# A delta-rule recurrence moved from VectorE to TensorE, with the schedule of the whole layer rewritten

## The chip, the cores and the metric

The kernel runs on all 8 cores of one Trainium2 chip. Each core works alone on its own share: 2 of the 16 sequences, 512 tokens of 128 features each. Nothing is exchanged between cores. The metric is the time of one execution on the device, in microseconds (us), that of the slowest core. Engines are named as in the profile: PE is TensorE, DVE is VectorE, ACT is ScalarE, POOL is GpSimd, SP is SyncE.

## The reference, cut to what matters

One layer: a delta-rule attention with 16 heads of width 8, a gated feed-forward part, a layer norm, then a linear layer on inputs rounded to fp8, and a second layer norm.

```python
x = rmsnorm(hidden, ln1)
q, k = l2norm(silu(x @ Wq)), l2norm(silu(x @ Wk))      # per head of 8
v, beta = silu(x @ Wv), sigmoid(x @ Wb)
def step(Sm, inp):                                     # Sm: 8 x 8 for each head
    Sk = einsum('bhkv,bhk->bhv', Sm, ki)
    Sm = Sm + bi * ki[..., :, None] * (vi - Sk)[..., None, :]
    oi = einsum('bhkv,bhk->bhv', Sm, qi)
h = hidden + o @ Wo
y = rmsnorm(h, ln2)
h = h + silu(y @ Wg) * (y @ Wu) @ Wd
x = layernorm(hidden + h)
x = layernorm(x + to_fp8(x / s) * s @ W8 + bias)
```

The step over tokens is a true recurrence. Both kernels take it in chunks of 8 tokens. Inside a chunk a small triangular system is solved ahead of time, so that 64 chunk steps remain that must follow one another.

## The kernel before

Tokens lie in 8 tiles of 128 rows: 64 tokens of each of the two sequences. The tiles are grouped in six segments of 1, 1, 2, 2, 1 and 1 tiles (`SEG_TILES`, L51), and every stage works on a segment.

Ahead of the recurrence, ScalarE squares x (L571), VectorE makes the reciprocal roots with a seed and two corrections of small operations (`rsqrt`, L836), ScalarE scales x, TensorE transposes and projects it (L386), ScalarE applies Silu and Tanh (L593). SyncE then sends q, k, v and beta by small DMAs to a layout with one partition for each sequence, head and quarter of a segment (L330). There VectorE (segment 0) or GpSimd (the others) makes the scaled rows, the products of all pairs of keys in a chunk (L272) and the triangular solve (L280). A second round of DMAs repeats the rows in a layout in which a partition owns a head and two of the 8 value columns (L347); for segment 0 TensorE does this with selection matrices (L399, L408).

The recurrence is `scan` (L961), 64 chunks, all of it on VectorE with five operations each: the old state times the rows w (L989), a sum (L994), a copy of the old state (L996), the new parts (L1000), and a running sum along the chunk which gives all eight states of it (L1005):

```python
V.tensor_reduce(nu[:], w, AX_X, ALU.add).then_inc(scan_ok, 1)
...
V.tensor_tensor_scan(states[s % 2][:, n].rearrange("p g i -> p (g i)"), keep,
                     d[:].rearrange("p g i -> p (g i)"), 0.0, ALU.mult, ALU.add).then_inc(scan_ok, 1)
```

Between these five operations VectorE does one operation each of the other stages. Which, is set by a list written out by hand (`plan`, L1119), whose entries say from which chunk on a stage may begin; at most two stages run beside the scan. Read-outs (state times query) are done by GpSimd (L794) and partly by VectorE (L1009), and TensorE gathers them with selection matrices (L424). TensorE and ScalarE walk the remaining stages segment by segment in a fixed order: output projection (L442), transposed y, gate and up products (L462), down product (L475), the linear layer in three bf16 parts (L495). Every engine takes its instructions strictly in the order written, with semaphore waits between.

## Time and profile before

| what | value |
|---|---|
| median of 3 runs (lowest to highest) | 236.29 us (235.72 to 236.61) |
| the profiled execution's own time | 235.91 us |
| its span, slowest core | 234.4 us |
| spans of the 8 cores | 230.6 to 234.4 us |
| granted TensorE clock, mean of the slowest core | 0.647 of full |

The span runs from the first to the last instruction of the core; the 1.5 us by which the execution's time is longer lie around it. A page of the profile gives busy time by engine, then groups of instructions by source line. In such a group the number after "x" is the count, then come the total busy time, the mean of one in ns, and the idle time of the engine just before them with what ended it. Busy time of GpSimd and of TensorE is rougher than that of the others.

### The profile page before, as it was taken

Reading aid. Unit: us, or ns where it says so; the run is one execution under the profiler, and the core shown is the slowest. Engines: PE = TensorE matmul, PEld = TensorE weight load, DVE = VectorE, ACT = ScalarE, POOL = GpSimd, SP = SyncE. Lnnn points to the kernel's source line nnn. Section 1 sums busy time; section 2 is a strip of 40 time slices with the busy share of each in tenths; the row PEclk is TensorE's granted clock in tenths of the full one; section 3 lists DMA queues with packets and bytes.
Section 4 is the critical chain, followed back from the end, with each engine's and each line's share of the span. In section 5 each row is a group of like instructions: output and inputs, shape, how many; then the busy total and the mean of one; then the engine's idle time right before and its main releaser. Section 6 shows DMA issues by size and latency. Waiting matters only on the chain.

```text
span 234.4 us, 3267 instructions; the slowest of 8 cores (230.6 to 234.4 us)
## 1 busy us (share of the span) xinstructions
PE 101.8 (43%) x428; PEld 84.1 (36%) x428; DVE 189.0 (81%) x721; ACT 48.4 (21%) x162; POOL 114.6 (49%) x220
## 2 busy tenths in 40 slices
PE   0365747752000500942263053073675882386720
PEld 0244537742000400842153042051562672185610
DVE  2344994899989998999989988889788899946573
ACT  3445150242000001201120013021014112312410
POOL 0050487298859883045878577874334345300000
PEclk9999575555555555575555557559765599558975
DMA  4922203241018500830000600060000000000000
GB/s 97 310 88 48 67 23 92 52 108 34 0 24 155 144 16 20 181 92 0 4 0 6 141 14 0 4 136 8 0 13 0 0 4 22 1 0 0 24 15 12
DMA packets 14182, 11.45 MB, mean 49 GB/s; under 512 B 7536, under 2 KB 12656, under 8 KB 14160
## 3 DMA queue, kind: packets, MB, share of 16 engines
q1 hardware_dynamic: 12960, 10.24, 18.7%
q10 hardware_dynamic: 1008, 0.80, 1.1%
q14 instruction: 18, 0.15, 0.3%
q0 software_dynamic: 192, 0.20, 0.3%
q8 instruction: 4, 0.07, 0.1%
HBM read 2.64 MB, written 0.52 MB: 14 GB/s over the span
## 4 chain that ended last, share of the span: by engine, by line
DVE 45%; issue 27%; PE 14%; ACT 4%; SPq 3%; DMA 3%; DVEq 1%; ACTq 0%
DVE states L1005 9%; DVE dn L1000 6%; DVE ws L989 5%; PE bank L471 5%; DVE nu L994 5%; SPq L334 3%; DVE dn L996 3%; DMA xa<-x 2%; PE bank L435 2%; PE bank L482 2%; PE bank L440 1%; DVE osum L1025 1%; PE bank L383 1%; DVE own_qs L303 1%; DVE rows L291 1%
## 5 line engine op out<-in xcount | busy, mean ns | idle before, releaser
L1005 DVE TENSOR_TENSOR_SCAN states<-cs,dn 128x144 f32<-128x144 f32 x64 | 37.7, 588 | 3.9 <-issue 0.8
L303 POOL TENSOR_TENSOR qs<-states,kwq 128x256 f32<-128x256 f32 (+1 forms) x30 | 17.7, 611 | 35.4 <-DVE states L1005 35.4
L989 DVE TENSOR_TENSOR ws<-kwq,states 128x128 f32<-128x128 f32 x63 | 27.9, 443 | 4.4 <-DVE ws L957 1.1
L1000 DVE TENSOR_TENSOR dn<-nu,kwq 128x128 f32<-128x128 f32 x64 | 24.3, 380 | 0.1
L288 POOL TENSOR_TENSOR solve_tmp<-pair,rows 128x192 f32<-128x192 f32 (+10 forms) x35 | 21.1, 602 | 5.7 <-POOL pair L787 1.0
L291 POOL TENSOR_TENSOR rows<-rows,solve_tmp 128x192 f32<-128x192 f32 (+10 forms) x35 | 21.0, 599 | 5.0
L435 PE MATMUL bank<-osum,cs 128*128 128x64 f32 (+1 forms) x48 | 10.5, 394 | 24.9 <-DVE osum L1025 24.9
L994 DVE TENSOR_REDUCE nu<-ws 128x16 f32<-128x144 f32 x64 | 19.0, 297 | 2.2
L435 PEld LDWEIGHTS bank<-osum,cs 128*128 128x128 f32 x48 | 10.0, 308 | 25.5 <-issue 25.5
L803 POOL TENSOR_TENSOR qs<-qs 128x128 f32<-128x128 f32 (+2 forms) x30 | 15.4, 515 | 4.3
L482 PE MATMUL bank<-w2s,act 128*128 128x128 f32 x64 | 11.6, 335 | 13.6 <-DVE act L1040 13.6
L395 PE MATMUL bank<-xT,wqkvb 128*128 128x128 f32 (+1 forms) x48 | 15.4, 501 | 4.0 <-ACT xT L588 4.0
L471 PE MATMUL bank<-yT,wg 128*128 128x128 f32 (+1 forms) x48 | 15.1, 461 | 3.7 <-ACT yT L673 3.7
L996 DVE COPY dn<-states 128x16 f32<-128x16 f32 x63 | 15.6, 248 | 0.1
L482 PEld LDWEIGHTS bank<-w2s,act 128*128 128x128 f32 x64 | 10.4, 240 | 14.6 <-issue 14.3
L395 PEld LDWEIGHTS bank<-xT,wqkvb 128*128 128x128 f32 x48 | 12.2, 329 | 6.9 <-issue 5.8
L277 POOL TENSOR_TENSOR pprod<-rows 128x96 f32<-128x96 f32 (+10 forms) x35 | 13.9, 429 | 0.0
L471 PEld LDWEIGHTS bank<-yT,wg 128*128 128x128 f32 x48 | 11.2, 294 | 6.0 <-issue 5.1
L471 PE MATMUL bank<-yT,wu 128*128 128x128 f32 (+1 forms) x48 | 13.4, 422 | 0.0
L264 POOL TENSOR_TENSOR rows<-raw,rsb 128x128 f32<-128x128 f32 (+1 forms) x5 | 3.1, 620 | 19.3 <-DVE rsb L928 18.9
L383 PE MATMUL bank<-w1s,y 128*128 128x128 f32 x8 | 2.9, 419 | 21.0 <-ACT y L565 21.0
L440 PE MATMUL bank<-xa,w1s 128*128 128x128 f32 (+1 forms) x24 | 8.6, 452 | 7.6 <-ACT oT L657 6.5
(127 smaller groups left out, 266.2 us busy)
## 6 DMA issues: line engine op xcount, KB each, us to landing
kwq<-rows SPq DMA_DIRECT2D x8, 384.0 KB, 6.5
kwq<-rows SPq DMA_DIRECT2D x12, 192.0 KB, 3.6
raw<-qkvb SPq DMA_DIRECT2D x16, 64.0 KB, 2.3
w2s<-pack SPq DMA_DIRECT2D x1, 961.5 KB, 9.4
cs<-consts SPq DMA_DIRECT2D x1, 841.5 KB, 7.6
raw<-qkvb SPq DMA_DIRECT2D x26, 32.0 KB, 2.0
w1s<-pack ACTq DMA_DIRECT2D x1, 264.5 KB, 3.0
xa<-x SPq DMA_DIRECT2D x4, 64.0 KB, 3.6
```

The costliest lines, as they stand in the source:

```text
L288: k = did(tt(t, coef, r[:, :, :, j:j + 1].broadcast_to(shape), ALU.mult))
L291: added = tt(r[:, :, :, j + 1:], r[:, :, :, j + 1:], t, ALU.add)
L303: return tt(dst[:, :, v].rearrange("p k (c i) -> p c k i", i=C), st, qq, ALU.mult)
L395: last = mm(bank[:, i * w:(i + 1) * w], wqkvb[:, which, :], cols(xT[s % 2], s), start=True, stop=True)
L435: last = mm(dst, select[:, b, v, :], osum_of(s)[:, v].rearrange("p (m t) -> p m t", t=TT), start=(v == 0), stop=(v == V2 - 1))
L471: last = mm(bank[:, i * w:(i + 1) * w], weights[:, c * P:(c + 1) * P], cols(yT, s), start=True, stop=True)
L482: last = mm(ps_z[:, j * P:(j + 1) * P], act[:, half, at:at + P], wd[:, c, :], start=False, stop=(j == n - 1 and c == FC - 1))
L989: tt(w[:, :, :, 0:DK].rearrange("p i v k -> p v k i"), rows_w.unsqueeze(1).broadcast_to(shape), before.rearrange("p (v k) -> p v k", v=V2) ...
L994: V.tensor_reduce(nu[:], w, AX_X, ALU.add).then_inc(scan_ok, 1)
L996: V.tensor_copy(d[:, :, 0], before).then_inc(scan_ok, 1)
L1000: tt(d[:].rearrange("p (v k) i -> p v k i", v=V2)[:, :, :, 1:], nu[:].rearrange("p i v -> p v i").unsqueeze(2).broadcast_to(shape), rows_k ...
L1005: V.tensor_tensor_scan(states[s % 2][:, n].rearrange("p g i -> p (g i)"), keep, d[:].rearrange("p g i -> p (g i)"), 0.0, ALU.mult, ALU.add ...
```

## The change

The whole layout and order of the kernel are new; arithmetic for the layer is the same.

- Tokens in a tile now lie with chunk first: a tile is 8 chunks of 8 tokens of both sequences. There are five segments, of 1, 1, 2, 2 and 2 tiles. Features stay on partitions ("lanes"), so no DMA carries q, k and v to another layout. The pair products are made elementwise on lanes and summed over a head's 8 features by a product with a block matrix (`heads`) on TensorE.
- The recurrence holds the state as 128 x 64 numbers (`hist`): feature rows, and for both sequences 4 heads of 8 value columns. One chunk step (`chain`, `copy_delta`, `next_state`) is: TensorE places the chunk's u rows in PSUM by a product, adds the product of its w rows with the old state; ScalarE copies the two 32 x 32 blocks on the diagonal to `delta`; TensorE lays the old state in another PSUM bank by an identity product and adds the key rows times `delta`; VectorE multiplies the bank by a mask and writes the new `hist`.
- The key rows as stationary operand (`k4`) are filled by 16 DMAs for each segment, issued by SyncE.
- Read-outs are split. The part inside a chunk is made by GpSimd from the pairs of queries and keys (`apply_coefs`), the part from the old state by 16 small products a tile (`cross_terms`), which ScalarE gathers (`cross_copy`).
- The reciprocal roots for x, h and the two layer norms go to GpSimd as an addition and a power of -0.5 (`root`); the scaling of the later weights too. Every stage after the recurrence works on one tile at a time.
- The order on each engine comes from a table, `AT`, that gives each stage a place in units of chunk steps: instruction group n of the recurrence stands at n - 0.25 to n + 0.75, and `weave` merges all streams by that number. `GAP` spreads the parts of a stage; at 0.001 they stand in one block.

The diff, cut to its core:

```diff
-SEG_TILES = (1, 1, 2, 2, 1, 1)
+SEG_TILES = (1, 1, 2, 2, 2)
...
+AT = {
...
+    "pe_wo": (8.07, 16.71, 26.17, 35.67, 43.03, 51.96, 60.08, 150.95),
+    "pe_gu": (12.19, 20.12, 29.04, 39.21, 46.2, 55.17, 103.31, 224.12),
+    "act_y": (11.13, 18.93, 28.52, 37.55, 45.43, 54.44, 62.59, 144.32),
+    "pool_apply": (-18.05, 5.2, 17.75, 34.06, 73.26),
+    "pool_rooth": (8.02, 22.1, 31.89, 36.75, 71.15, 84.31, 102.95, 151.5),
+    "dve_solve": (-21.13, 1.07, 8.25, 23.34, 41.34),
...
+def weave(streams):
+    rows = list(streams)
+    while rows:
+        row = min(rows, key=lambda r: r[0])
+        if next(row[2], rows) is rows:
+            rows.remove(row)
+        else:
+            row[0] += row[1]
...
+            def keys_to_rows(s):
+                first, n = TILE0[s], SEG_TILES[s]
+                if s == 0:
+                    sp.wait_ge(k4_zero, 1)
+                sp.wait_ge(hat_ok, 2 * s + 1)
+                if first + n > K4_TILES:
+                    sp.wait_ge(state_ok, (first + n - K4_TILES) * TC)
+                slots = slice(first % K4_TILES, first % K4_TILES + n)
+                for c in range(PAIRS_OF_CHUNKS):
+                    for g in range(NG):
+                        own = slice(g * P // NG, (g + 1) * P // NG)
+                        sp.dma_start(k4[g:P:NG, slots, c, own],
+                                     hat_qk[s % 2][c * P // PAIRS_OF_CHUNKS:(c + 1) * P // PAIRS_OF_CHUNKS, 0:n, D + own.start:D + own.stop]
+                                     ).then_inc(k4_in[s], 16)
+                    yield
...
+            def chain(n):
+                m, c = n // TC, n % TC
+                s, q = SEG_OF[m], tile_in_seg(m) * QT + c * NB
+                rows = slice(c % 2 * P // 2, (c % 2 + 1) * P // 2)
+                nu = ps_nu[rows, 0:NB * GC]
+                wu = wu4_of(s)[:, :, q:q + NB].rearrange("p x b i g -> p x (b i g)")
+                if c == 0:
+                    pe.wait_ge(wu4_ok, s + 1)
+                if n >= 2:
+                    pe.wait_ge(delta0_ok, n - 1)
+                    pe.wait_ge(delta1_ok, n - 1)
+                placed = mm(nu, wu[:, 1], place, start=True, stop=(n == 0))
+                yield
+                pe.wait_ge(hist_ok, n + 1)
+                if n > 0:
+                    mm(nu, wu[:, 0], hist[:, n % HIST, :], start=False, stop=True).then_inc(nu_ok, 1)
+                    mm(ps_state[:, 0:NB * GC], ident, hist[:, n % HIST, :], start=True, stop=False)
+                else:
+                    placed.then_inc(nu_ok, 1)
+                yield
+                if c == 0 and m == TILE0[s]:
+                    pe.wait_ge(k4_in[s], 16 * NG * PAIRS_OF_CHUNKS)
+                pe.wait_ge(delta0_ok, n + 1)
+                pe.wait_ge(delta1_ok, n + 1)
+                mm(ps_state[:, 0:NB * GC], k4[rows, m % K4_TILES, c // 2, :], delta[rows, :],
+                   start=(n == 0),
+                   stop=True).then_inc(state_ok, 1)
+                yield
...
+            def cross_terms(m):
+                s, j = SEG_OF[m], tile_in_seg(m)
+                take("u")
+                released["u"] = ((oT_ok, m + 1),)
+                pe.wait_ge(q4_ok, s + 1)
+                dst = ps_u[0:GC, :].rearrange("p (g t) -> p g t", g=NG)
+                for c in range(TC):
+                    n = m * TC + c
+                    pe.wait_ge(hist_ok, n + 1)
+                    for b in range(NB):
+                        at = (c * NB + b) * C
+                        last = mm(dst[:, :, at:at + C], hist[:, n % HIST, b * GC:(b + 1) * GC],
+                                  q4_of(s)[:, j * QT + c * NB + b], start=True, stop=True)
+                        if c == TC - 1 and b == 1:
+                            last.then_inc(cross_ok, 1)
+                    yield
...
+            def spread_wu(s):
+                sc.wait_ge(solved, s + 1)
+                if s >= 2:
+                    sc.wait_ge(nu_ok, start_of(s - 1))
+                for g in range(NG):
+                    made = activation(wu4_of(s)[:, :, :, :, g].rearrange("p x q i -> p (x q) i"),
+                                      kinds_of(s, KB_K, V_K + 1).rearrange("p k q i -> p (k q) i"), ACT.Copy,
+                                      scale=group[:, g:g + 1])
+                    if g == NG - 1:
+                        made.then_inc(wu4_ok, 1)
+                    yield
...
+            def copy_delta(n):
+                row = n % TC % 2 * P // 2
+                sc.wait_ge(nu_ok, n + 1)
+                if n == 0:
+                    sc.wait_ge(delta_zero, 1)
+                if n >= 2:
+                    sc.wait_ge(state_ok, n - 1)
+                activation(delta[row:row + GI, 0:GC], ps_nu[row:row + GI, 0:GC], ACT.Copy).then_inc(delta0_ok, 1)
+                row += GI
+                activation(delta[row:row + GI, GC:], ps_nu[row:row + GI, GC:2 * GC], ACT.Copy).then_inc(delta1_ok, 1)
+                yield
...
+            def cross_copy(m):
+                sc.wait_ge(cross_ok, m + 1)
+                if m >= 1:
+                    sc.wait_ge(wo_ok, m)
+                for g in range(NG):
+                    rows = slice(g * GC, (g + 1) * GC)
+                    made = activation(oT[rows, :], ps_u[0:GC, g * P:(g + 1) * P], ACT.Copy)
+                    if g == NG - 1:
+                        made.then_inc(oT_ok, 1)
+                    yield
...
+            def root(dst, src, n, eps):
+                after(did(nc.gpsimd.tensor_scalar(src, src, eps, None, ALU.add)))
+                return tt(dst, src, minus_half[:, 0:1].broadcast_to([P, n]), ALU.pow)
...
+            def root_h(m):
+                pool.wait_ge(ssh_ok, m + 1)
+                if m >= 2:
+                    pool.wait_ge(y_ok, m - 1)
+                root(rsh[m % 2][:], ssh[m % 2][:], 1, RMS_EPS).then_inc(rsh_ok, 1)
+                yield
...
+            def apply_coefs(s):
+                pool.wait_ge(coef_q_ok, pieces_before[s + 1])
+                pool.wait_ge(solved, s + 1)
+                pool.wait_ge(prod_q_ok, s + 1)
+                n = seg_chunks(s)
+                rows, queries = kinds_of(s, KB_K, V_K + 1), kinds_of(s, Q_K, K_K + 1)
+                def product(j, x, dst):
+                    shape = [P, x.stop - x.start, n, C - j]
+                    return did(tt(dst, q_block(coef_q[s % 2], s, j).unsqueeze(1).broadcast_to(shape),
+                                  rows[:, x, :, j:j + 1].broadcast_to(shape), ALU.mult))
+                if s >= 1:
+                    pool.wait_ge(applied_ok, s)
+                product(0, slice(1, 2), queries[:, 1:2])
+                yield
+                k = product(0, slice(0, 1), applied_block(s, 0)[:, 0:1])
+                yield
+                for j in range(C):
+                    if j < C - 1:
+                        product(j + 1, slice(0, 2), applied_block(s, j + 1))
+                        yield
+                    after(k)
+                    x = slice(0, 1 if j == 0 else 2)
+                    added = tt(queries[:, x, :, j:], queries[:, x, :, j:], applied_block(s, j)[:, x], ALU.add)
+                    if j < C - 1:
+                        k = did(added)
+                    else:
+                        added.then_inc(applied_ok, 1)
+                    yield
...
-            def scan(s, n, beside):
...
-                tt(w[:, :, :, 0:DK].rearrange("p i v k -> p v k i"), rows_w.unsqueeze(1).broadcast_to(shape),
-                   before.rearrange("p (v k) -> p v k", v=V2).unsqueeze(3).broadcast_to(shape),
-                   ALU.mult).then_inc(scan_ok, 1)
-                next(beside, None)
-                dve.wait_ge(scan_ok, base + 1)
-                V.tensor_reduce(nu[:], w, AX_X, ALU.add).then_inc(scan_ok, 1)
-                d = dn[n % 2]
-                V.tensor_copy(d[:, :, 0], before).then_inc(scan_ok, 1)
-                next(beside, None)
-                dve.wait_ge(scan_ok, base + 2)
-                shape = [P, V2, DK, C]
-                tt(d[:].rearrange("p (v k) i -> p v k i", v=V2)[:, :, :, 1:],
-                   nu[:].rearrange("p i v -> p v i").unsqueeze(2).broadcast_to(shape),
-                   rows_kb.unsqueeze(1).broadcast_to(shape), ALU.mult).then_inc(scan_ok, 1)
-                next(beside, None)
-                dve.wait_ge(scan_ok, base + 4)
-                V.tensor_tensor_scan(states[s % 2][:, n].rearrange("p g i -> p (g i)"), keep,
...
+            def next_state(n):
+                dve.wait_ge(state_ok, n + 1)
+                if n + 1 >= HIST:
+                    dve.wait_ge(cross_ok, (n + 1 - HIST) // TC + 1)
+                tt(hist[:, (n + 1) % HIST, :], ps_state[:, 0:NB * GC], smask, ALU.mult).then_inc(hist_ok, 1)
+                yield
...
```

## Rows read from the trace of the kernel before

**Rows 1.** The page, its first line and part 1: busy time of each engine.

```profile
span 234.4 us, 3267 instructions; the slowest of 8 cores (230.6 to 234.4 us)
PE 101.8 (43%) x428; PEld 84.1 (36%) x428; DVE 189.0 (81%) x721; ACT 48.4 (21%) x162; POOL 114.6 (49%) x220
```

**Rows 2.** The page, part 5: line engine op tiles | busy, mean ns | idle before.

```profile
L1005 DVE TENSOR_TENSOR_SCAN states<-cs,dn 128x144 f32<-128x144 f32 x64 | 37.7, 588 | 3.9 <-issue 0.8
...
L989 DVE TENSOR_TENSOR ws<-kwq,states 128x128 f32<-128x128 f32 x63 | 27.9, 443 | 4.4 <-DVE ws L957 1.1
```

**Rows 3.** Timeline (start us, us, engine, line): recurrence begins, ends; last issue.

```profile
39.53 0.48 DVE L989 TENSOR_TENSOR ws<-kwq,zero_state 128x128 f32<-128x128 f32 x1 [3.05 <-ACT ws L648]
...
203.84 0.46 DVE L1005 TENSOR_TENSOR_SCAN states<-cs,dn 128x144 f32<-128x144 f32 x1
...
232.44 0.34 ACTq L701 DMA_DIRECT2D out<-yout  x1
```

**Rows 4.** The timeline at full clock: hops between ScalarE and TensorE.

```profile
214.98 0.37 ACT L565 ACTIVATE y<-bank,rsh 128x128 f32<-128x128 f32 x1 [2.03 <-DVE rsh L858]
...
215.46 0.14 PEld L383 LDWEIGHTS bank<-w1s,y 128*128 128x128 f32 x1 [0.67 <-issue]
...
215.49 0.30 PE L383 MATMUL bank<-w1s,y 128*128 128x128 f32 x1 [0.51 <-ACT y L565]
...
215.89 0.28 ACT L673 ACTIVATE yT<-bank 128x128 f32<-128x128 f32 x1 [0.54 <-PE bank L383]
```

**Rows 5.** Half clock: a lone product, a stream of 64, of 128 columns.

```profile
204.49 0.42 PE L383 MATMUL bank<-w1s,y 128*128 128x128 f32 x1
...
206.01 1.94 PE L435 MATMUL bank<-osum,cs 128*128 128x64 f32 x8 [1.10 <-DVE osum L1025]
...
207.75 1.17 PE L471 MATMUL bank<-yT,wg 128*128 128x128 f32 x4
```

**Rows 6.** The timeline, full clock: eight products of 128 columns.

```profile
213.92 1.06 PE L482 MATMUL bank<-w2s,act 128*128 128x128 f32 x8
```

**Rows 7.** The timeline, ScalarE out of PSUM, two operations in a row.

```profile
12.80 0.27 ACT L604 ACTIVATE qkvb<-bank 128x128 f32<-128x128 f32 x1
12.96 0.28 ACT L605 ACTIVATE qkvb<-bank 128x128 f32<-128x128 f32 x1
```

**Rows 8.** VectorE grouped with its shapes; one operation with a PSUM source.

```profile
L1040 DVE TENSOR_TENSOR act<-gate,bank 128x256 f32<-128x256 f32 x16 | 6.5, 408 | 4.2 <-PE bank L471 3.4 <-ACT gate L678 0.8
```

**Rows 9.** The windows: busy (count) per engine, then PEclk, DMA share, GB/s.

```profile
39.00:45.00 6.00, 6.00 (x30) 6.00 (x30) 4.98 (x22) 1.19 (x6) 1.25 (x4) 0.50 0.17 37
93.00:99.00 6.00, 5.48 (x25) 5.24 (x24) 5.59 (x22) 1.55 (x5) 0.00 (x0) 0.50 0.80 152
189.00:195.00 6.00, 4.38 (x38) 3.92 (x35) 5.86 (x27) 0.38 (x1) 2.47 (x7) 1.00 0.01 3
207.00:210.00 3.00, 3.00 (x16) 3.00 (x16) 0.60 (x3) 0.66 (x2) 0.00 (x0) 0.50 0.00 0
213.00:222.00 9.00, 6.38 (x52) 5.68 (x52) 6.22 (x38) 3.00 (x9) 0.00 (x0) 1.00 0.05 15
```

**Rows 10.** The timeline, GpSimd: seven products of 112 to 16 columns, two of 256.

```profile
28.00 2.19 POOL L277 TENSOR_TENSOR pprod<-rows 128x112 f32<-128x112 f32 x7
...
167.80 1.38 POOL L303 TENSOR_TENSOR qs<-states,kwq 128x256 f32<-128x256 f32 x2 [6.38 <-DVE states L1005]
```

**Rows 11.** The timeline, SyncE's issues of small transfers.

```profile
13.83 22.72 SPq L334 DMA_DIRECT2D raw<-qkvb  x22
```

**Rows 12.** The timeline: first square of x; dependent small VectorE operations.

```profile
3.81 0.31 ACT L574 ACTIVATE x_squares<-xa 128x128 bf16<-128x128 f32 x1 [0.74 <-DMA xa<-x]
...
5.14 0.17 DVE L842 TENSOR_SCALAR rsx<-x_x 128x2 int32<-128x2 int32 x1
5.42 0.16 DVE L845 TENSOR_TENSOR x_t<-rsx 128x2 f32<-128x2 f32 x1
```

More of the change, by code:

```diff
@@ new lines, in seg_tokens, with pieces, start_of, stage @@
+def seg_tokens(s):
+    return SEG_TILES[s] * P
+def seg_chunks(s):
+    return SEG_TILES[s] * QT
+def pieces(n):
+    return [(a, min(a + PIECE, n)) for a in range(0, n, PIECE)]
+def start_of(s):
+    return TC * TILE0[s]
+def stage(name, i, work, *args):
+    at = AT[name][i]
+    return [at, GAP.get(name, 0.0), work(*args)]
+def weave(streams):
[6 more added lines that the diff above has]
+            row[0] += row[1]
@@ L337, in build @@
+        bank_of = {}
+        pieces_before, a_pieces_before = ([sum(len(pieces(pairs * seg_chunks(i))) for i in range(s))
+                                           for s in range(NSEG + 1)] for pairs in (Q_PAIRS, A_PAIRS))
         block = ctx.enter_context(nc.Block())
@@ new lines, in x_and_h, with down @@
+            def x_and_h(m):
+                take("z")
+                released["z"] = ((w_ok, m + 1),)
+                pe.wait_ge(xh_ok, m + 1)
+                mm(ps_z[:, 0:D], ident, xh[m % 2][:], start=True, stop=False)
+                yield
+            def down(m):
+                pe.wait_ge(act_ok, m + 1)
+                for c in range(FC):
+                    last = mm(ps_z[:, 0:D], act[m % 2][:, c * P:(c + 1) * P], wd[:, c, :], start=False,
+                              stop=(c == FC - 1))
+                    if c == FC - 1:
+                        last.then_inc(wd_ok, 1)
+                    yield
@@ L1148, in _ @@
[L1148 to L1157 removed]
+            streams = [stage("dve_isc", 0, inverse_scale), stage("dve_rows", 0, first_rows),
+                       stage("dve_aprod", 0, first_products)]
```

1491 lines of the change are left out of this document (653 added, 838 removed).

## The prediction

> **What bounds the kernel now.** I read the page first, then the groups, then the timeline. VectorE is busy for 189.0 of 234.4 us, 81%, and no other engine passes 49% [rows 1]. The two costliest groups are two of the five operations of a chunk, 588 and 443 ns each, 64 and 63 times, with hardly any idle time ahead [rows 2]. The recurrence runs from 39.5 to 204.3 us [rows 3], 164.8 us for 64 chunks or 2.57 us a chunk, and VectorE does all other stages' small work between. So three parts stand one behind the other: 39.5 us before, 164.8 of recurrence, 30.1 behind it.
>
> **The change: one step of the new recurrence.** It goes round four engines' queues, so hops count. At the full clock ScalarE ends y at 215.35, the weight load starts at 215.46 and the product at 215.49, it ends at 215.79, ScalarE starts at 215.89 [rows 4]. That is 0.11 into TensorE, 0.03 to the product, 0.30 for a lone product of 128 columns, 0.10 out. At half clock the lone product takes 0.42 [rows 5]. The new ones stream 64 columns: I take off 0.06 at full and 0.12 at half clock (a column costs 1.03 and, in streams, about 2.1 ns, below), so 0.24 and 0.30.
> - State to nu in PSUM: 0.11 + 0.03 + product = 0.38 full, 0.44 half.
> - ScalarE: 0.10 hop, then two small copies. Two of 128 columns start 0.16 apart and last 0.28 [rows 7]; of 32 columns I take 0.22 and a start 0.10 later: 0.42. Bounds 0.35 and 0.54. The identity product lies under this.
> - TensorE again: hop, a second wait (estimate 0.06), product: 0.44 full, 0.50 half.
> - VectorE: 0.10 hop and one operation with a PSUM source. 256 columns take 0.408 [rows 8]; at about 1 ns a column, 64 would take 0.21; I take 0.25, so 0.35. This group's mean is no higher than one such operation, while L1005 and L989 have means above their shortest runs; I add nothing for GpSimd beside it.
>
> Sum 1.59 us full, 1.71 half; for the 8 steps of a tile 12.7 and 13.7. Five VectorE operations leave each step and one comes.
>
> **What else TensorE must do, in the same queue.** For each tile, in columns: x 128, projections 400, four transposes 512, key sums 448, query sums 576, cross terms 512, output 384, y 128, gate and up 1024, x and h 128, down 512, last layer some 250; 5,000 in all. Four products of 128 take 1.17 at half clock, of which the stream's step is 0.265, or 2.07 ns a column [rows 5]; eight at full take 1.06, 1.03 ns a column [rows 6]. So 10.3 us a tile at half clock and 5.2 at full. The engine rests in a step while ScalarE copies (0.3 left beside the identity product) and while VectorE masks (0.3 beside the next `placed`). Most of this work stands in blocks (`GAP` 0.001; gate and up are eight products in one place), and a block hides one rest only. With some twelve blocks a tile, and the cross and output products spread, I hide 5.1 at half and 3.3 at full. Left: 5.2 and 1.9 a tile. Bounds: all hidden (0), none hidden (10.3, 5.2).
>
> **Queues of the others.** ScalarE has per tile some 26 operations beside the copies, about 8 us by rows 7, in steps with 1.2 us free each, also in blocks (four for w and u of 256 columns, four for oT). VectorE has the solve (14 dependent operations), the gate product (512 columns, 0.7), statistics and rounding, about 8 us a tile. Each sometimes stands in front of a step: I take 0.25 us a step, 2.0 a tile (bounds 0 and 0.6 a step, the latter one 512-column operation met each time). So a tile costs 16.6 at full and 20.9 at half clock.
>
> **The clock.** In 39 to 45 us TensorE is busy 100% with products of 32 and 128 columns and stays at 0.50; at 93 to 99 and 207 to 210, with wider streams, too, and it is 1.00 only afterwards. At 189 to 195 it keeps 1.00 at 73% busy, at 213 to 222 at 71% [rows 9]. The new loop is small products with rests, and a burst every few steps: as in 39 to 45 for most of the time, with some full stretches behind bursts. I take a mean of 0.7, 0.4 of the way from half to full: 19.2 a tile, 153.6 for eight.
>
> A page of the Trainium skill speaks for more: "TensorE: Matmul & The Clock Gate", on the HAM clock gate, says that sustained activity releases the throttle and that only idling brings it back. By that rule the new loop, which never rests a microsecond, would run at the full clock all through; 39 to 45 us does not agree, 189 to 222 does.
>
> **GpSimd.** Seven products with 448 columns together take 2.19, two of 256 take 1.38 [rows 10]: an operation costs 0.185 + 1.98 ns a column. Per segment of two tiles: scaling 1,024 columns in 2 operations 2.4; key pairs 896 in 7, 3.1; query pairs 1,152 in 8, 3.8; `apply_coefs` 4,352 in 17, 11.8; 21.1 together. A segment of one tile 13.6, the first 10 (VectorE does part). Sum 87, later weights 4 and sums with the bias 4. Then 28 roots: an addition and a power, one waiting for the other. No row shows a power on GpSimd; below, two fixed parts and a wait, 0.5; above I allow 3.0; I take 1.0, nearer to what rows 10 cost. In all 123 us, 115 before. By its queue the first `root_h` is reached near 47 us, when the chain is at step 10 (y stands at 11.13), so the first steps can't go under 2.1 us; 19.2 / 8 = 2.4 is above it. Later it has to do 74 us until step 54, 1.8 a step. So GpSimd is close behind, and hidden.
>
> **Ahead of the recurrence.** The first square starts at 3.8 as now [rows 12]. Scaled weights, transposed x, projection, Silu, Tanh, square: to 8. A sum over heads and nine small dependent operations, 0.28 apart [rows 12]: 11.1. Two scalings 11.9; four transposes and a copy 13.5; seven pair products 15.5; group sum behind other work 17.3; 14 dependent solve operations at 0.48: 24; four spreads 25.8. The 16 key DMAs run beside it: SyncE's issues take up to 22.72 for 22, 1.0 each [rows 11], mostly waits; at 0.6 they end at 21.5, landed by 23.5. At 1.0 each it would be 30. I take 26, bounds 24 and 31. 13.5 us saved, since no DMA stands in the path of the rows.
>
> **Behind it.** One tile instead of a segment's rest: cross terms 1.2, output, gate and up, down, last layer 4.0 at 0.7 clock, ScalarE nine stages 4.1, VectorE 3.3, three roots 3.0, some 24 hops of 0.11 2.6, store issued by SyncE 0.4 and 2.0 from the last issue to the end (232.44 to 234.4 [rows 3]): 20.6, and 1.4 for tile 6 in front: 22. Bounds 19 and 28.
>
> **Sum.** 26 + 153.6 + 22 = 201.6 span, and 1.5 around it (235.9 - 234.4) = 203. The profiled execution is 0.4 under the median, so I say 204.
>
> **The rivals.**
> 1. The clock stays full. 8 x 16.6 = 133; total 26 + 133 + 22 + 1.5 = 182. For: rows 9 at 73%; against: 39 to 45.
> 2. GpSimd sets the pace, if a root costs 3 us: root_h at 55, 102 us more until step 54, 2.44 a step, and 6 more at the end: 26 + 156 + 28 + 1.5 = 212. For: 24 roots in its queue between long products; against: they are one element wide.
> 3. Slower: nothing hides. A block of TensorE's queue waits for its own producer at the moment in which the chain is ready, and at half clock the loop is chain plus all blocks: 13.7 + 10.3 = 24.0 a tile, 192; total 241.5. For: 12 blocks a tile in strict order behind three engines; clock 0.50 for most of before. Against: the places in `AT` are a step behind their producers. It decides from 23.3 us a tile: (235.9 - 49.5) / 8.
> 4. The step doesn't do what it says, because the k4 DMAs of a segment come late and every segment start waits: SyncE's queue holds a store in front of the last 16 issues. Bounded at 10 us once, inside the range.
>
> **Chances.** Forecast, with its own range 190 to 220: 0.44. Rival 1: 0.19. Rival 2: 0.08. Rival 3: 0.20. Other mishaps and rival 4: 0.09, half of them slower. So faster 0.75, same (within 0.5%, about what this kernel's runs can tell from no change) 0.03, slower 0.22. The range 178 to 238 holds rivals 1 and 2 and leaves most of rival 3 outside.
>
> **What would show it.** VectorE's busy share falls under 65%; the masks stand 2.2 to 2.6 us apart on average, and in steps with no block 1.6 to 1.75. First mask near 27 us, last near 180. Gaps of the chain lie at gate and up, query sums and projections. Granted clock 0.6 to 0.8 in the loop. Wrong would be: free steps over 2.0 (hops mis-sized), ScalarE waiting for `root_h` (rival 2), a root over 2 us, blocks longer than their columns say, first mask after 32 us.

## The result and the profile after

The changed kernel takes 267.85 us (median of 4 runs, 264.47 to 270.25) against 236.17 for the kernel before in the same runs. A kernel's executions come in a fast and a slower state, and the ratio, 1.125 (95% interval 1.115 to 1.135), as well as every difference to the kernel after below goes by fast ones alone, here two of four with a median of 265.8 us. The change makes the kernel slower by 29.6 us; I had said 204. The profiled execution took 264.47 us.

The page after, its first line, part 1 and the head of part 4 (the chain that ended last, as shares of the span); they answer to [rows 1]:

```profile
span 262.9 us, 4942 instructions; the slowest of 8 cores (259.2 to 262.9 us)
PE 226.3 (86%) x1174; PEld 167.0 (64%) x1174; DVE 90.3 (34%) x307; ACT 109.9 (42%) x350; POOL 115.5 (44%) x239
PE 73%; ACT 9%; DVE 7%; issue 6%; DMA 2%; DVEq 0%; POOL 0%; ACTq 0%; SPq 0%; POOLq 0%
```

VectorE went from 81% to 34%, as the change says. TensorE went from 43% to 86%, and the chain is 73% TensorE. The groups of the new step, with shapes, answer to [rows 2]:

```profile
L442 PE MATMUL ps_state<-hist,w1s 128*128 128x64 f32 x126 | 36.3, 382 | 0.0
L450 PE MATMUL ps_state<-delta,k 64*128 64x64 f32 x128 | 36.1, 375 | 5.6 <-ACT delta L666 3.8
L437 PE MATMUL ps_nu<-cs,wu 128*64 128x64 f32 x128 | 26.1, 298 | 0.7 <-ACT wu L623 0.7
L441 PE MATMUL ps_nu<-hist,wu 128*64 128x64 f32 x126 | 24.4, 288 | 1.4 <-DVE hist L1001 0.7
L499 PE MATMUL ps_g<-yT,wg 128*128 128x128 f32 x64 | 14.3, 396 | 0.0
L1001 DVE TENSOR_TENSOR hist<-ps_state,cs 128x64 f32<-128x64 f32 x63 | 14.2, 225 | 114.2 <-PE ps_state L450 113.8 <-issue 0.3
L664 ACT ACTIVATE delta<-ps_nu 32x32 f32<-32x32 f32 x64 | 12.0, 187 | 77.7 <-PE ps_nu L441 77.2 <-PE ps_nu L437 0.2
```

Here is what I had missed. The code issues one product at L450 in each of 64 steps, and the trace has 128 records; L442 has 126 for 63; L499 has 64 for 8 tiles of 4. **Every fp32 product is two records** (a transpose, also in fp32, is one: L490 has 8 records for 8 tiles). The 63 masks wait 113.8 us for L450 and the 64 copies 77.2 for L441: both engines stand idle while TensorE goes on. The windows (busy us and count by engine: PE, PEld, DVE, ACT, POOL; then PEclk) show it over the loop (the 1.00 of the first row is a label that the durations contradict, see below):

```profile
30.00:50.00 20.00, 18.95 (x82) 13.59 (x80) 8.52 (x28) 7.58 (x27) 16.16 (x35) 1.00 0.06 9
90.00:110.00 20.00, 19.91 (x109) 15.20 (x109) 5.29 (x17) 8.59 (x29) 7.67 (x19) 0.75 0.02 3
190.00:210.00 20.00, 19.62 (x85) 15.34 (x85) 4.41 (x16) 6.58 (x27) 5.28 (x13) 0.50 0.02 5
sum 200.00, PE 191.12 PEld 143.61 DVE 65.91 ACT 89.71 POOL 93.34; mean PE 19.11 PEld 14.36 DVE 6.59 ACT 8.97 POOL 9.33
```

TensorE is busy for 191 of the 200 us from 30 to 230. Busy isn't the same as full: the records of a block overlap, each lasts about 0.42 us at the half rate and the next starts 0.21 behind it. A step without a block in it, from the timeline (start us, us):

```profile
36.64 0.23 DVE L1001 TENSOR_TENSOR hist<-ps_state,cs 128x64 f32<-128x64 f32 x1 [0.57 <-PE ps_state L450]
...
37.01 0.45 PE L441 MATMUL ps_nu<-hist,wu 128*64 128x64 f32 x2
...
37.38 0.69 PE L442 MATMUL ps_state<-hist,w1s 128*128 128x64 f32 x2
...
37.60 0.19 ACT L664 ACTIVATE delta<-ps_nu 32x32 f32<-32x32 f32 x1 [1.87 <-PE ps_nu L441]
37.82 0.19 ACT L666 ACTIVATE delta<-ps_nu 32x32 f32<-32x32 f32 x1
...
38.15 0.65 PE L450 MATMUL ps_state<-delta,k 64*128 64x64 f32 x2
...
38.91 0.23 DVE L1001 TENSOR_TENSOR hist<-ps_state,cs 128x64 f32<-128x64 f32 x1 [0.77 <-PE ps_state L450]
```

It is 2.27 us (36.64 to 38.91), all at the half rate; the shortest at the full rate is 1.88. And a block that stands between the identity product and L450 in another step:

```profile
153.44 0.69 PE L442 MATMUL ps_state<-hist,w1s 128*128 128x64 f32 x2
153.92 2.02 PE L499 MATMUL ps_g<-yT,wg 128*128 128x128 f32 x8
155.73 1.91 PE L506 MATMUL ps_u<-yT,wu 128*128 128x128 f32 x8
...
157.01 0.63 PE L506 MATMUL ps_u<-yT,wu 128*128 128x128 f32 x2
...
157.58 0.69 PE L450 MATMUL ps_state<-delta,k 64*128 64x64 f32 x2
```

(The row at 157.01 is the last two of the eight records at 155.73: six records in 1.28 us, 0.213 each.) Gate and up are eight products in sixteen records, 3.7 us in which ScalarE's copies were long done. I had priced them at 1,024 columns x 2.07 ns = 2.1.

### The profile page after: what moved, and what is told of

The parts are those of the page before. It is cut to its first block, busy times and chain, and to the rows that moved or that the text cites. A ratio compares the mean times of both kernels' runs of the same rounds, so it can differ in the third digit from the quotient of the medians.

```text
span 262.9 us, 4942 instructions; the slowest of 8 cores (259.2 to 262.9 us)
## 1 busy us (share of the span) xinstructions
PE 226.3 (86%) x1174; PEld 167.0 (64%) x1174; DVE 90.3 (34%) x307; ACT 109.9 (42%) x350; POOL 115.5 (44%) x239
## 4 chain that ended last, share of the span: by engine, by line
PE 73%; ACT 9%; DVE 7%; issue 6%; DMA 2%; DVEq 0%; POOL 0%; ACTq 0%; SPq 0%; POOLq 0%
PE ps_state L450 12%; PE ps_state L442 11%; PE ps_nu L437 7%; PE ps_nu L441 6%; PE ps_u L466 5%; ACT wu L623 5%; PE ps_g L499 4%; PE ps_pre L423 4%; PE ps_u L506 4%; PE ps_pre L393 3%; PE ps_z L521 3%; PE ps_pre L415 3%; PE ps_pre L401 2%; PE ps_h L481 2%; DMA xa<-x 2%
## 5 line engine op out<-in xcount | busy, mean ns | idle before, releaser
L1001 DVE TENSOR_TENSOR hist<-ps_state,cs 128x64 f32<-128x64 f32 x63 | 14.2, 225 | 114.2 <-PE ps_state L450 113.8
L664 ACT ACTIVATE delta<-ps_nu 32x32 f32<-32x32 f32 x64 | 12.0, 187 | 77.7 <-PE ps_nu L441 77.2
L450 PE MATMUL ps_state<-delta,k 64*128 64x64 f32 x128 | 36.1, 375 | 5.6 <-ACT delta L666 3.8
L450 PEld LDWEIGHTS ps_state<-delta,k 64*128 64x128 f32 x128 | 26.3, 255 | 18.0 <-issue 16.5
L442 PE MATMUL ps_state<-hist,w1s 128*128 128x64 f32 x126 | 36.3, 382 | 0.0
L771 POOL TENSOR_SCALAR mv<-mv 128x1 f32<-128x1 f32 x16 | 3.7, 231 | 62.5 <-DVE mv L1025 62.5
L442 PEld LDWEIGHTS ps_state<-hist,w1s 128*128 128x128 f32 x126 | 25.9, 256 | 6.0
L437 PE MATMUL ps_nu<-cs,wu 128*64 128x64 f32 x128 | 26.1, 298 | 0.7 <-ACT wu L623 0.7
L441 PE MATMUL ps_nu<-hist,wu 128*64 128x64 f32 x126 | 24.4, 288 | 1.4 <-DVE hist L1001 0.7
L871 POOL TENSOR_TENSOR lanes<-lanes,applied 128x128 f32<-128x128 f32 (+10 forms) x40 | 24.8, 620 | 0.6
L856 POOL TENSOR_TENSOR applied<-coef_q,lanes 128x128 f32<-128x128 f32 (+10 forms) x40 | 23.4, 591 | 0.0
L437 PEld LDWEIGHTS ps_nu<-cs,wu 128*64 128x64 f32 x128 | 15.6, 173 | 9.3 <-issue 5.1
L466 PE MATMUL ps_u<-q,hist 128*32 128x32 f32 x256 | 19.8, 214 | 0.7 <-ACT q L651 0.6
L441 PEld LDWEIGHTS ps_nu<-hist,wu 128*64 128x64 f32 x126 | 16.1, 180 | 6.3 <-issue 4.6
L623 ACT ACTIVATE wu<-lanes,cs 128x512 f32<-128x512 f32 (+1 forms) x20 | 17.3, 1007 | 0.6 <-DVE lanes L989 0.4
L466 PEld LDWEIGHTS ps_u<-q,hist 128*32 128x32 f32 x256 | 13.7, 123 | 5.4 <-issue 1.2
L499 PE MATMUL ps_g<-yT,wg 128*128 128x128 f32 x64 | 14.3, 396 | 0.0
## 6 DMA issues: line engine op xcount, KB each, us to landing
w1s<-pack ACTq DMA_DIRECT2D x1, 264.5 KB, 3.5
```

The lines of the kernel that those rows point to most:

```text
L437: placed = mm(nu, wu[:, 1], place, start=True, stop=(n == 0))
L441: mm(nu, wu[:, 0], hist[:, n % HIST, :], start=False, stop=True).then_inc(nu_ok, 1)
L442: mm(ps_state[:, 0:NB * GC], ident, hist[:, n % HIST, :], start=True, stop=False)
L450: mm(ps_state[:, 0:NB * GC], k4[rows, m % K4_TILES, c // 2, :], delta[rows, :], start=(n == 0), stop=True).then_inc(state_ok, 1)
L466: last = mm(dst[:, :, at:at + C], hist[:, n % HIST, b * GC:(b + 1) * GC], q4_of(s)[:, j * QT + c * NB + b], start=True, stop=True)
L499: last = mm(ps_g[:, c * P:(c + 1) * P], wg[:, c * P:(c + 1) * P], yT[m % 2][:], start=True, stop=True)
```

## The experiments

The interval behind each time is that of its ratio to the kernel before in the same runs. The kernel after's own interval is 2.4 us to either side, so differences to it of 3 us say nothing.

**e2_double_gate_up**: gate and up computed twice over, eight more fp32 products a tile.

```
-                for c in range(FC):
+                for c in range(2 * FC):
+                    at = slice(c % FC * P, (c % FC + 1) * P)
...
```

> Every gate and up product is made twice (the second overwrites the first), 8 products of 128 columns more a tile, nothing else. Theory A, TensorE's strict queue sets the pace because each fp32 product is two MATMUL records: 8 more products are 2.1 us a tile at the fast rate and 3.9 at the slow one, so 17 to 31 us more in all. Rival B, the hops of the recurrence's chain set the pace and background work hides in TensorE's rests: under 5 us more. Rival C, GpSimd sets the pace: no change.

277.16 us, ratio 1.174 (1.170 to 1.178), 11 above the kernel after. More work on TensorE costs time, more than rivals B and C allowed and less than the least of theory A, 17: all three missed. The timeline shows one place where it went: the second half of the longer block ran faster than the first.

```profile
159.82 3.73 PE L500 MATMUL ps_g<-yT,wg 128*128 128x128 f32 x16
163.34 2.27 PE L508 MATMUL ps_u<-yT,wu 128*128 128x128 f32 x16
```

Sixteen records in 3.73, then sixteen in 2.27: the rate changed inside the block. Here a part of what was added was paid for by the clock; over 60 to 240 us the granted clock is the same as in the kernel after, 0.71 on both profiled cores, so this doesn't account for all that theory A expected and didn't come.

**e3_bf16_gate_up**: gate and up weights and the transposed y in bf16, so those 64 products are single records.

```
+        ..., sb("wg", [P, F], BF16), sb("wu", [P, F], BF16)
+        ..., two("yT", [P, P], BF16)
```

> wg, wu and the transposed y are bf16, so that a gate or up product is one MATMUL record in place of two; output differs by rounding. Theory A: the 8 products of a tile go from 3.9 to about 1.4 us at the slow rate (2.1 to 0.8 fast), 10 to 20 us less in all. Rival B (hops) and rival C (GpSimd): no change, within 2 us.

267.4 us, ratio 1.124 (1.119 to 1.129): no change against the kernel after. Theory A missed, and B and C had said just this, for reasons that other runs exclude (e5 and e7). The two groups fell from 27.2 us to 9.2, but TensorE's busy time fell by 1.4 only, since the other products grew:

```profile
L442 PE MATMUL ps_state<-hist,w1s 128*128 128x64 f32 x126 | 38.6, 404 | 0.0
```

The mean of one such record is a gauge of the clock that needs no label: it is 0.299 in the stretch 214 to 222 of the kernel after (full rate), 0.449 in a run at half rate from end to end (below), 0.382 over the kernel after. That puts 45% of these records at the full rate after ((449 - 382) / 150), and 30% in e3: an estimate. The windows agree with it; first the kernel after, then e3:

```profile
60.00:240.00 180.00, 171.80 (x973) 132.27 (x973) 56.35 (x197) 78.95 (x251) 73.19 (x140) 0.71 0.02 5
...
60.00:240.00 180.00, 171.07 (x878) 126.35 (x878) 56.22 (x193) 78.18 (x249) 71.78 (x137) 0.62 0.02 5
```

The granted clock falls from 0.71 to 0.62 (0.71 to 0.73 and 0.62 to 0.65 over the eight cores). What was saved was given back by the clock; no run holds the clock still to show that this is the whole of it.

**e4_two_vector_ops**: the identity product undone; the new state is masked and then added to the old one by VectorE.

```
-                    mm(ps_state[:, 0:NB * GC], ident, hist[:, n % HIST, :], start=True, stop=False)
...
+                tt(change[n % 2][:], ps_state[:, 0:NB * GC], smask, ALU.mult).then_inc(change_ok, 1)
+                dve.wait_ge(change_ok, n + 1)
+                tt(hist[:, (n + 1) % HIST, :], hist[:, n % HIST, :], change[n % 2][:], ALU.add).then_inc(hist_ok, 1)
```

> The identity product is undone: TensorE makes only the key product, VectorE masks it and then adds it to the old state, two operations a step. Theory A: 0.4 to 0.69 us of TensorE's time leave each step (25 to 44 us in all), of which the part under ScalarE's copies was hidden, and VectorE's addition and its wait put about 0.35 on each step (22 us): between 15 us less and 10 more, and TensorE's busy time 35 us lower. Rival B (hops set the pace): the full 20 to 22 us more.

275.34 us, ratio 1.166 (1.161 to 1.171), 9.6 above the kernel after, at the upper edge of theory A and well under rival B's 20. TensorE's busy share falls to 78% (11 us less, where I expected 35) and the second VectorE operation, 313 ns, joins the step. TensorE now waits 18.5 us for ScalarE's copies, 3.8 before. The identity product is worth its place: it costs less than the operation that it saves. So the length of the step counts even with less work on TensorE; a part can be the clock, as L441's records take 302 ns on the mean for 288.

**e5_no_power**: GpSimd's power becomes a multiplication, so norms come out as other numbers; its work is 11 us shorter.

```
-                return tt(dst, src, minus_half[:, 0:1].broadcast_to([P, n]), ALU.pow)
+                return tt(dst, src, minus_half[:, 0:1].broadcast_to([P, n]), ALU.mult)
```

> The power of GpSimd's roots is left out: a multiplication of the same shape stands in its place, so norms are wrong. Theory A: no change but for the tail, where three roots stand in a row, at most 2 us less. Rival C, GpSimd's queue sets the pace: 10 us or more less.

269.39 us, ratio 1.142 (1.136 to 1.148); not faster than the kernel after. In the profiled execution seven cores span 257.8 to 259.9 us and one, at a lower clock, 268.6, which makes the time. GpSimd doesn't set the pace. Its two operations of a root in the kernel after, with the wait that it stood in for the second group:

```profile
L772 POOL TENSOR_TENSOR rsl<-mv,minus_half 128x1 f32<-128x1 f32 x16 | 9.1, 568 | 2.4
...
L771 POOL TENSOR_SCALAR mv<-mv 128x1 f32<-128x1 f32 x16 | 3.7, 231 | 62.5 <-DVE mv L1025 62.5
```

0.23 + 0.57 us, and 62.5 us of waiting for others.

**e6_spread**: the gate, up and down products spaced out in TensorE's written order.

```
-    "pe_gu": 0.001, "pe_z": 0.001, "pe_down": 0.001, ...
+    "pe_gu": 0.1, "pe_z": 0.001, "pe_down": 0.13, ...
```

> Only the order on TensorE changes: the four gate and the four up products are spaced 0.1 step apart in the written order and the down products 0.13 step, so that each block is cut by the chain's products instead of standing in front of them. Theory A (the blocks of 3 to 4 us stand in the way of the chain; what the chain leaves free is then not filled): the long gaps between masks, 5.4 to 6.4 us in the kernel after, fall to 3.5 or less, the time falls by 5 to 12 us, to 256-263. Theory C (TensorE is full at the rate that its clock grants, so order is worth little): the gaps fall but their neighbours grow, 265-272. A granted clock lower than 0.71 beside an unchanged time would say that the clock took back what the order gave.

281.58 us, ratio 1.189 (1.186 to 1.192), 15.6 above the kernel after: both theories missed. The masks' wait for L450 fell from 113.8 to 97.6 us, but ScalarE's for L441 rose from 77.2 to 86.1, and the gaps between masks did not shrink: the longest is 8.1 us for 6.4, the mean 3.41 for 3.15. Single products in the place of blocks took longer (the down records 384 ns each for 324, those of L442 399 for 382), and TensorE was busy 243.9 us for the same 1174 records. How much of the 15.6 is the clock and how much the later gate and down stages isn't settled.

**e7_bf16_chain**: the chain's four products read the upper halves of their fp32 operands as bf16, which rounds the recurrence's numbers toward zero.

```
+            def high(ap):
+                if ap.dtype != F32:
+                    return ap
+                ap = ap.bitcast(BF16)
+                return ap[..., 1::2] if False else ap[tuple([slice(None)] * (len(ap.shape) - 1) + [slice(1, None, 2)])]
...
+            def mm_half(dst, a, b, **kw):
+                return real_mm(dst, high(a), high(b), **kw)
...
-                    mm(nu, wu[:, 0], hist[:, n % HIST, :], start=False, stop=True).then_inc(nu_ok, 1)
+                    mm_half(nu, wu[:, 0], hist[:, n % HIST, :], start=False, stop=True).then_inc(nu_ok, 1)
```

> The chain's four products a step read the upper halves of their fp32 operands as bf16 (the recurrence is then rounded down; nothing else changes), so that each is one record instead of two; the background stays in fp32. 250 records of TensorE go. Theory A (the second record of each product, in the chain itself, is what my sum left out): a step at half rate falls from 2.27 to about 1.8 us, 64 x 0.45 = 29 us less at most, 20 to 29: 239-248. Theory C (what is freed on TensorE is given back by a lower clock, as when gate and up were made bf16): 260-270, with a granted clock below 0.70 and products of the background that take longer. Theory B (hops and other engines' queues bound it): 262-270 with the clock unchanged.

230.04 us, ratio 0.971 (0.969 to 0.974): 36 less than the kernel after, more than theory A allowed (29 at most), and faster than the kernel before. The page has 254 records fewer and 53 us less of busy TensorE:

```profile
PE 173.0 (76%) x920; PEld 115.6 (51%) x920; DVE 93.8 (41%) x307; ACT 109.4 (48%) x350; POOL 117.3 (51%) x239
```

**e8_bf16_all**: all fp32 products so, the background's too.

> Every fp32 product, of the chain and of the background, reads the upper halves of its operands as bf16 (one record each, numbers coarser); the transposes and the fp8 linear stage are untouched. This is the kernel that my forecast in effect priced: one record a product. Theory A (the records were the failed term, the rest of the sum stands): 204 plus what the prologue and tail showed beyond it (5 and 9 us) = 218, range 205-228, even with the clock at half in most places (a step 1.7 to 1.9 us). Theory C (the clock takes back the saving): 245 or more. Theory B (hops and waits of other engines): 235-250 with TensorE idle more than 40%.

202.46 us, ratio 0.855 (0.853 to 0.856), 63 less than the kernel after: below even theory A's 205 to 228, and far from C and B. Its numbers are coarser: what e8 to e12 return lies 2.1 to 2.3% off the reference, so they are kernels to measure with, not to use. Its page and the same step from its timeline:

```profile
PE 110.7 (55%) x627; PEld 62.9 (31%) x627; DVE 94.0 (47%) x307; ACT 109.2 (54%) x350; POOL 117.9 (59%) x239
```

```profile
48.63 0.21 DVE L1011 TENSOR_TENSOR hist<-ps_state,cs 128x64 f32<-128x64 f32 x1
...
48.99 0.23 PE L378 MATMUL ps_nu<-hist,wu 128*64 128x64 bf16 x1 [0.68 <-DVE hist L1011]
...
49.38 0.19 ACT L674 ACTIVATE delta<-ps_nu 32x32 f32<-32x32 f32 x1 [0.71 <-PE ps_nu L378]
49.59 0.19 ACT L676 ACTIVATE delta<-ps_nu 32x32 f32<-32x32 f32 x1
...
49.92 0.21 PE L378 MATMUL ps_state<-delta,k 64*128 64x64 bf16 x1 [0.42 <-ACT delta L676]
...
50.24 0.22 DVE L1011 TENSOR_TENSOR hist<-ps_state,cs 128x64 f32<-128x64 f32 x1
```

1.61 us against 2.27: 0.22 less in L441's place, 0.44 less in L450's, the hops and ScalarE's copies the same to 0.03. Its gate and up blocks:

```profile
95.56 0.58 PE L378 MATMUL ps_g<-yT,wg 128*128 128x128 bf16 x4 [0.21 <-ACT yT L711]
95.94 0.63 PE L378 MATMUL ps_u<-yT,wu 128*128 128x128 bf16 x4
...
96.16 0.41 PE L378 MATMUL ps_u<-yT,wu 128*128 128x128 bf16 x2
```

From the start of the four gate products to the start of the four up products, right behind them, it is 0.38 us here (95.56 to 95.94) and 1.81 in the kernel after (153.92 to 155.73), both at the half rate. That overstates the ratio somewhat, as the first record of a block stands out of step. Inside the blocks one record follows another after 0.107 us here (the last two of the up products start at 96.16, 0.21 behind the first) and after 0.213 in fp32. So a product of 128 columns takes 0.107 us in bf16 and 0.427 in fp32, four times as much, not twice: two records, and each twice as long. The weight load of a record is shorter too, 0.105 us on the mean for 0.256 in the identity product of the chain. These runs take both away together and don't tell them apart.

**e9_bf16_background**: the reverse, the chain in fp32 and the background read as bf16.

> The complement of the chain's run: every product of the background reads the upper halves of its operands (one record each), the chain's four products a step stay in fp32 with two records each. With 268 for both in fp32, 230 for the chain alone in bf16 and 202 for both, the two savings are 38 and 28 us if they add up. Theory A (both streams share TensorE, so each record taken away counts about alike; the background has 12.4 products a step's tile share less): 240, range 232-247. Theory C (the saving of the background is given back by the clock while the chain's fp32 products keep TensorE near its limit): 255-268, with products of the chain slower than 390 ns. It also tells whether the gain of the chain's run came from the step itself: then this one is near 268 minus what the blocks of TensorE cost, 245.

236.06 us, ratio 0.999 (0.997 to 1.001), as theory A said. So 36 us for the chain and 30 for the background, 66 by themselves and 63 together: the two add up nearly. And this run was at half rate from end to end: its lone transposes take 444 to 447 ns, its shortest steps 2.22 to 2.28 us as the one shown of the kernel after, and

```profile
L452 PE MATMUL ps_state<-hist,w1s 128*128 128x64 f32 x126 | 43.5, 449 | 0.0
```

It is 30 us faster than the kernel after, although that one has 45% of these records at the full rate. The clock alone is not the cause.

**e10_before_bf16**: the kernel before with all its fp32 products read as bf16.

> The kernel before with the same reading of all its fp32 products (upper halves, one record each); its recurrence is on VectorE and GpSimd and stays in fp32. It is the other half of the comparison: does the change pay once products are single records? If VectorE and GpSimd bound it, as the profile of before read, the time moves by the few places where a TensorE block stands on the path: 228-236. If TensorE's blocks at its ends (prologue 39 us, tail 32 us) counted for much, 220-228. Against 202 for the changed kernel in the same reading, either says that the change would pay and that the second record is what turned it.

227.67 us, ratio 0.964 (0.961 to 0.966), on the border of the two expectations. VectorE stays at 84% of the span:

```profile
PE 38.8 (17%) x238; PEld 22.4 (10%) x238; DVE 189.2 (84%) x721; ACT 46.8 (21%) x162; POOL 114.3 (51%) x220
```

With bf16 products on both sides the change brings 227.7 to 202.5, ratio 0.887 (0.8548 / 0.9638; 0.883 to 0.891 from the ends of the two intervals); with fp32 products it brings 236.2 to 265.8. So the price of an fp32 product turns the sign of the move. That these two kernels are only for measuring leaves it open whether a usable kernel can have the whole gain; e7 and e13 have a part of it.

**e11_bf16_most**: as e8, but the input projection and the identity products of x, h and the biased activations stay in full width.

> A version meant to be faster than both: the chain and most of the background (key and query sums, cross terms, output projection, gate, up, down) read upper halves, the input projection and the three identity products that carry x, h and the biased activations in full width stay in fp32. Between 230 (chain alone) and 202 (all): of the 28 us between them it keeps the share of the records it takes, some 480 of 542: 205-212 if records count, 215-228 if the clock gives part back.

207.44 us, ratio 0.879 (0.877 to 0.881), inside the 205 to 212 that I gave if records count.

**e12_bf16_all_filled**: e8 with four more identity products a step in TensorE's rest.

```
+                    for _ in range(4):
+                        mm_half(ps_state[:, 0:NB * GC], ident, hist[:, n % HIST, :], start=True, stop=True)
```

> The kernel with every product in one record, and four more identity products a step (the same old state into the same bank, ahead of the one that counts), in the time in which TensorE waits for ScalarE's copies. They are to raise TensorE's share of busy time without a longer chain. In the run without them the granted clock is 1.00 in every row, but a 128-column transpose takes 0.43-0.44 us, which is the price at half rate. Theory D (that run was at half rate from end to end, and more work in the same time gets the full rate): transposes fall to about 0.27 us in parts, rows of the clock move off 1.00, and the time stays or falls: 190-203. Theory E (the fill only adds columns; 4 x 64 columns at half rate are 0.21 us, hidden up to the 0.3-0.5 us wait): 202-210 and transposes stay at 0.43 us.

203.23 us, ratio 0.860 (0.857 to 0.863): theory E. 252 more records, 12 us more busy time, 0.8 us more in all: what falls into a rest is free. But for one stretch the rate stayed at half: the lone transposes took 446 ns on the mean. On this core it rose from 125.3 to 128.7 us, where TensorE had but two products to do, 0.19 us each for 0.23 ahead. The page's clock says 1.00 for all the time up to there and 0.50 behind it, though the durations on both sides are those of the half rate:

```profile
PEclk9999999999999999999999999755555555555555
```

**e13_chain_gate_up**: e7 and e3 together, the chain read as bf16 and gate and up held in bf16.

> The chain's run (230) with the gate and up weights and the transposed y held in bf16 besides (rounded when they are written), as in the run that made gate and up alone single records and gained nothing. Theory A (records count wherever they stand, once the clock's share is the same): 64 of the 293 background records that lie between 230 and 202 go, each of 128 columns, 0.11 us a column block at half rate: 64 x 0.11 = 7 us, 221-226. Theory C (the clock takes it back again, as it did with the chain in fp32): 228-232 and a granted clock lower than in the chain's run, 0.69 to 0.77.

222.79 us, ratio 0.945 (0.943 to 0.947). The edit that gave nothing with the fp32 chain gives 7.3 us here (6.2 by the ratios), as 64 records should. It is 13.1 us faster than the kernel before and keeps fp32 in all other products; it does so by coarser numbers in the recurrence, not by the change as it stands.

A variant that lets PSUM carry the state over the steps, with no identity product, wasn't tried.

## Why the prediction was wrong, step by step

**The step that failed: TensorE's prices, one record taken for one product.** [rows 5] has "x4" and "x8" beside TensorE's blocks, [rows 6] "x8". I read them as four, eight and eight products; they are two, four and four. The counts of the kernel before give it away: L482 issues 32 products in all (four for each of 8 tiles) and has 64 records, while the 8 transposes of y at L383 have 8. The only lone product that I used, L383, is a transpose, and that is one record even in fp32, so the two readings seemed to agree.

```profile
L482 PE MATMUL bank<-w2s,act 128*128 128x128 f32 x64 | 11.6, 335 | 13.6 <-DVE act L1040 13.6
...
L383 PE MATMUL bank<-w1s,y 128*128 128x128 f32 x8 | 2.9, 419 | 21.0 <-ACT y L565 21.0
```

A record itself I had priced somewhat high, 0.265 us where 0.213 was measured; the count outweighs that. From this came
- the stream. I had 2.07 and 1.03 ns a column. By the blocks of the kernel after (starts of gate and up 1.81 us apart at 153.92, 0.95 at 67.80, for 512 columns each, the start of the block included) it is 3.54 at half and 1.86 at full rate, 1.7 and 1.8 times as much. Some 4,100 of the 5,000 columns a tile are of this kind, the rest transposes and bf16: about 16 us a tile at half and 9 at full, where I had 10.3 and 5.2.
- the chain's lone products. 0.45 and 0.65 at half rate where I had 0.30; 0.30 and 0.40 to 0.43 at full where I had 0.24.
- the rests. I hid 3.3 to 5.1 us a tile beside an identity product that now lasts 0.69 itself.

A step came to 2.27 at half rate and 1.88 at the shortest, against 1.71 and 1.59. A tile came to 25.2 us (masks 3.15 apart on the mean) against 19.2. A step without a block still goes at the pace of its latency: 2.27 is the sum of mask, products, copies and hops in the step shown, while from one start to the next in a row of work the chain's four products hold TensorE for 0.27, 0.35, 0.48 and 0.61 us at half rate (146.81, 147.08, 153.44, 157.58), 1.71 a step or 13.7 a tile. Eight such steps are 18.2; the blocks make the rest of the 25.2. With the background TensorE has about 30 us of work a tile at half rate, and by the same reading of 213 to 218 (0.20, 0.23, 0.37, 0.34: 9.1 a tile) about 18 at full: estimates, and 25.2 lies between them, as the loop ran at the full rate for a part of the time only. So TensorE's work sets the time of a tile and the latency that of a free step. Less work on TensorE helped by 36 and 30 us (e7, e9), and a longer step cost 9.6 in spite of less such work (e4).

**Rival 3** named the place and the direction: TensorE's blocks in front of a ready chain, 24.0 us a tile, 241.5 us, decided from 23.3 a tile. Its unit price was as wrong as the forecast's; with the measured ones it would have said 18.2 + 16 = 34 a tile, and much was hidden or ran faster than that. I had given it 0.20.

**Where the profiled 264.5 came from**, against the sum of 203: prologue 30.9 for 26, loop 200.6 (30.9 to 231.5) for 153.6, tail 31.4 for 22. In the prologue the first pair products start at 17.62, where I had 13.5, so small operations ahead were already 4 us late; the group sum is 1.83 us, 0.53 in e8; and four spreads end it:

```profile
20.70 1.83 PE L415 MATMUL ps_pre<-prod_a,cs 128*128 128x448 f32 x2
...
28.50 2.28 ACT L623 ACTIVATE wu<-lanes,cs 128x256 f32<-128x256 f32 x4 [0.42 <-DVE lanes L989]
```

In e8 the first nu product is at 29.6 and the tail is 25: my lists of small operations were 3 to 4 us short at both ends, the rest is the records. That e8's 202.5 stands beside my 204 is in part chance: its background costs 0.83 ns a column (0.107 us for 128), where I had priced 2.07, and its clock was lower than I had said.

**What held.** VectorE under 65% (34%). ScalarE's two copies: 0.41 from the first's start to the second's end, 0.42 said. Hops: 0.14 to ScalarE, 0.11 to the weight load and 0.03 to the product, 0.11 to VectorE; the second wait that I had priced at 0.06 doesn't show. The mask 0.23 for 0.25. A root 0.23 + 0.57 and a wait, 1.0 said, and rival 2 doesn't occur (e5). The k4 transfers (rival 4) cost no wait that the trace shows. The clock in the loop: L442's pairs last 0.69 us until 52 us and 0.43 from 56.9 on, and from there the label changes with the durations; with half for all before, the loop's mean is 0.69 (an estimate), where I took 0.7. Rival 1 would need 1.0. Of the signs of being wrong that I had named, three came: free steps over 2.0, blocks longer than their columns say, and the first mask after 32 us (34.4; the last at 229.9, where I had 180).

**The clock** was in the sum as a number of its own; the runs show that it moves with what TensorE does. Fewer fp32 columns, a lower share at full rate: 0.62 for 0.71 in e3, and none at all in e8 and e9. A longer block rose to the full rate on its way (e2), without a higher mean. The Trainium skill, "TensorE: Matmul & The Clock Gate", on the HAM clock gate, has sustained activity lift the throttle. Of that, the block of e2 is an instance, 3.73 then 2.27; against it stands 190 to 210 of the kernel after, 98% busy and 0.50 all through.

## What to carry to other kernels

Before pricing an engine by rows of a trace, divide the record count of a line by the number of times the code issues it: here fp32 products are two records, transposes one. When work moves to an engine, add up that engine's stream for a whole loop pass at the lower clock (30 us a tile here) beside the latency chain; where it is above the time of a pass before (164.8 / 8 = 20.6 by [rows 3]), the loop can't get shorter at that rate. And where a product can be bf16 and its numbers stay good enough, that comes first: it was worth 36 us in the chain and decided whether the change pays.

## What the runs showed of the hardware

- An fp32 product is two records, an fp32 transpose one (L450: 128 for 64; L490: 8 for 8). Inside a stream of 128 columns at the half rate an fp32 product takes 0.427 us and a bf16 one 0.107 (e8). The ratio of the two kinds, four, is larger than that of the two clocks.
- The page's clock row tells less than durations do. It read 1.00 up to 70 us in the kernel after, while L442's pair took 0.69 at 37.38 (half rate) and gate's eight records took 1.11 at 67.80 (full rate); in e12 it fell from 1.00 to 0.50, while the durations were at the half rate before and after, but for 3.4 us. Ahead of its first change the label said 1.00 whatever the durations; from there on the two agreed.
- With the background in bf16 the records show the half rate over the whole run (e8, e9, and e12 but for 3.4 us); with it in fp32 the rate went to and fro.
- Removing work from a busy TensorE can give nothing (e3, -64 records, no change) and the same edit can give 6 to 7 us where the chain is in bf16 (e13). The gain of an edit on this engine depends on what else it does.
